# Attention and a routed mixture of 32 masked experts: rows gathered by inverted slot numbers, the expert weight in PSUM, unread matmuls at three places

### What is the reference?

```python
x = x + attention(layernorm(x), Wq, Wk, Wv, Wo, bo)
z = layernorm(x)
probs = softmax(z @ router_w.T)                   # 32 experts
gate, expert = max(probs), argmax(probs)          # one expert per token
w = clip(round(weight / 0.5), -1, 1) * scale[:, None]
x = x + gate * (z @ (w * expert_masks[expert]).T)
```

### What does the change do?

- Rows lie in a DRAM table in token order (normalised row, residual row); 128 spare zero rows follow. No row is scattered by slot, and the clearing of the slot area (12 loads of 2 MB) goes.
- For each token `match_slot` is a one-hot of its number among its expert's tokens, and `match_value` its expert's one-hot times the token number and times the gate. 16 accumulated matmuls turn them into the token and the gate of every slot. GpSimd gathers with these tokens, six experts ahead, and scatters the results with the same index.
- The rounded and scaled weight is written to PSUM (four banks of `score_ps`), its three steps behind the last normalisation; `y` uses the two `work` banks instead of four of `score_ps`.
- The masks come in other groups: 18 buffers, and the last five preloads wait until the second gather has landed.
- Unread matmuls: 48 transposes of the identity at the start, two 512-column products ahead of six of the last eight output tiles, 24 ahead of the first expert.
- The low part of the last output weight moves from GpSimd to VectorE.

```diff
@@ TensorE
+            def match(part):
+                first, n = ((0, NT), (NT, 4), (NT + 4, 4))[part]
+                if part < 2:
+                    pe.wait_ge(matched_pool, 2 * part + 2)
+                pe.wait_ge(matched_dve, 4 if part == 2 else 1)
+                for t in range(first, first + n):
+                    last = mm(match_ps, match_slot[:, t, :], match_value[:, t, :, :].rearrange("p a e -> p (a e)"),
+                              start=t == 0, stop=t == TILES - 1, skip_group_check=True)
                 if part == 2:
+                    last.then_inc(slots_matched, 1)
...
                     elif kind == "out":
+                        if h == HEADS and n > 1:
+                            spin(score_ps[:, 1, 512:1024], 2)
                         project_out(i, h - 1, n)
...
             pe.wait_ge(ident_in_place, 16)
+            for _ in range(48):
+                nc.tensor.transpose(score_ps[:, 1, 0:P], ident[:, :], ident[:, :])
...
+            def spin(dst, n):
+                for _ in range(n):
+                    mm(dst.rearrange("p (a n) -> p a n", a=4), ones_bf[:, :],
+                       ones_bf[:, :].rearrange("p (a n) -> p a n", a=1).to_broadcast([P, 4, P]), start=True, stop=True)
...
+            pe.wait_ge(bank_read, EMPTIED[JOB[(HEADS, "rk", 2)]])
+            spin(work[:, 1, :], 24)
             turn_rows(0)
@@ SyncE
             load_masks(len(free[2]))
-            sp.wait_ge(rows_sent[0], 16 * NT)
+            sp.wait_ge(bank_filled, JOB[LOGITS_JOB[3]] + 1)
+            sp.wait_ge(late_stored, 32)
+            sp.wait_ge(row_landed[1], 16)
             load_masks(len(free[3]))
-            sp.wait_ge(rows_sent[1], 16 * NT)
-            for e in range(ROW_BUFS):
-                load_rows(e)
...
+            load_masks(E - n_masks)
@@ VectorE
+            v.scalar_tensor_tensor(out=weight_ps.rearrange("p (c n) -> p c n", c=DC),
+                                   in0=weight_t[:, :].rearrange("p (c n) -> p c n", c=DC), scalar=ROUND,
+                                   in1=scale_t[:, :].rearrange("p (a n) -> p a n", a=1).to_broadcast([P, DC, D]),
+                                   op0=ALU.subtract, op1=ALU.mult).then_inc(weight_step, 1)
...
             def apply_mask(e):
                 dve.wait_ge(mask_in[e % n_masks], 16 * (e // n_masks + 1))
-                v.tensor_tensor(mask[e % n_masks][:, :], mask[e % n_masks][:, :], weight_t[:, :], ALU.mult
+                v.tensor_tensor(mask[e % n_masks][:, :], mask[e % n_masks][:, :], weight_ps, ALU.mult
                                 ).then_inc(weighted, 1)
...
+            dve.wait_ge(slots_matched, 1)
+            v.scalar_tensor_tensor(out=slot_token[:, :], in0=match_ps[:, 0:E], scalar=float(NO_TOKEN),
+                                   in1=spare[:, :].to_broadcast([P, E]), op0=ALU.add, op1=ALU.min).then_inc(placed, 1)
+            v.tensor_copy(slot_gate[:, :], match_ps[:, E:2 * E]).then_inc(placed, 1)
@@ GpSimd
-            def send_row(t):
-                src = early_rows[:, t, :] if t < NT else late_rows[:, t - NT, :]
-                p.indirect_dma_start(rows_d, bass.IndirectOffsetOnAxis(ap=slot_i[:, t:t + 1], axis=0), src, None
-                                     ).then_inc(rows_sent[t // NT], 16)
+            def gather(e):
+                if e >= ROW_BUFS:
+                    pool.wait_ge(y_added, e - ROW_BUFS + 1)
+                i = e % ROW_BUFS
+                p.indirect_dma_start(row_in[i][:, :], None, rows_d,
+                                     bass.IndirectOffsetOnAxis(ap=slot_token[:, e:e + 1], axis=0)
+                                     ).then_inc(row_landed[i], 16)
...
+            for e in range(ROW_BUFS):
+                gather(e)
             for e in range(E):
                 j = e % Y_BUFS
-                pool.wait_ge(idx_set, e + 1)
                 pool.wait_ge(y_added, e + 1)
-                p.indirect_dma_start(out_rows, bass.IndirectOffsetOnAxis(ap=out_idx[j][:, :], axis=0), y[j][:, :],
+                p.indirect_dma_start(out_rows, bass.IndirectOffsetOnAxis(ap=slot_token[:, e:e + 1], axis=0), y[j][:, :],
                                      None, bounds_check=B * T - 1, oob_is_err=False).then_inc(y_out[j], 16)
+                if e + ROW_BUFS < E:
+                    gather(e + ROW_BUFS)
```

More of the change, by code:

```diff
@@ L31 @@
 ROUND = 1.5 * 2.0 ** 23
[L34 to L38, removed]
+ROW = 2 * D
 NO_TOKEN = 2 * B * T
-CLEARED = 512
 UNITS = [
@@ L123 @@
         + [(HEADS, "r2", t) for t in range(NT + 5, TILES)]
-        + [(HEADS, "rk", 1), (HEADS, "lg", 3), (HEADS, "lt", 3), (HEADS, "rk", 2)])
+        + [(HEADS, "rk", 1), (HEADS, "lg", 3), (HEADS, "lt", 3), (HEADS, "mt", 0), (HEADS, "mt", 1), (HEADS, "rk", 2),
+           (HEADS, "mt", 2)])
 BANKED = ("q", "k", "v", "sum", "out", "ln", "r2", "lg", "lt", "rk")
 BY_ACT = ("r2", "lg")
-JOBS = PRELUDE + [(h, *s) for h in range(HEADS + 1) for s in steps(h) if s[0] in BANKED] + TAIL
+JOBS = (PRELUDE + [(h, *s) for h in range(HEADS + 1) for s in steps(h) if s[0] in BANKED]
+        + [job for job in TAIL if job[1] in BANKED])
 JOB = {job: i for i, job in enumerate(JOBS)}
@@ L172, in w_done, with block_kernel @@
     return JOB[(batch * H + n // 2 * 2 * REP, "v", NT // 2 - 1)] + 1
-ROW_BUFS, Y_BANKS, Y_BUFS = 6, 4, 4
-def block_kernel(nc, x, w, wo, bo, cosines, sines, negslopes, reach_near, reach_far, ident_in, token_in, past_in,
-                 expert_ids_in, earlier_in, empty_rows, router, weight, scale, masks, rows_d, x1_token_d, out):
+ROW_BUFS, Y_BANKS, Y_BUFS = 6, 2, 4
+def block_kernel(nc, x, w, wo, bo, cosines, sines, negslopes, reach_near, reach_far, ident_in, token_in, spare_in,
+                 slot_ids_in, expert_ids_in, earlier_in, empty_rows, router, weight, scale, masks, rows_d, out):
     ctx = ExitStack()
@@ L206, in block_kernel @@
         minus_half = sb("minus_half", [P, 1])
-        tokens = sb("tokens", [P, TILES, 2])
-        past = sb("past", [P, TILES])
+        tokens = sb("tokens", [P, TILES])
+        spare = sb("spare", [P, 1])
         stats = sb("stats", [P, NT, 6])
@@ L229, in block_kernel @@
         lowest = sb("lowest", [P, TILES])
-        slot_parts = sb("slot_parts", [P, 4, NT])
-        slot_i = sb("slot_i", [P, TILES], U32)
+        number = sb("number", [P, TILES])
+        gate = sb("gate", [P, TILES])
+        slot_ids = sb("slot_ids", [P, P])
+        slot_token = sb("slot_token", [P, E], U32)
+        slot_gate = sb("slot_gate", [P, E])
         counts = sb("counts", [P, E])
@@ L293, in block_kernel @@
         row_in = [sb(f"row_in{i}", [P, ROW]) for i in range(ROW_BUFS)]
+        match_value = at(place[0], "match_value", [P, TILES, 2, E])
         row_t = sb("row_t", [P, 2, D])
+        match_slot = at(place[0], "match_slot", [P, TILES, P])
         y = [sb(f"y{i}", [P, D]) for i in range(Y_BUFS)]
-        out_idx = [sb(f"out_idx{i}", [P, 1], U32) for i in range(Y_BUFS)]
+        out_idx = sb("out_idx", [P, 1], U32)
         odd = sb("odd", [P, 1])
         after = place[0]
-        second = base + NT * ACC * 4
-        free = [[e0 + 8192 * i for i in range(3)], [base, base + 8192], [after, after + 8192, second, second + 8192],
-                [early_at + 8192 * i for i in range(4)], [e1 + 8192], [e2 + 8192 * i for i in range(4)]]
+        second = base + NT * D * 4
+        free = [[e0 + 8192 * i for i in range(7)], [base, base + 8192], [after, after + 8192, second, second + 8192],
+                [e1 + 8192] + [e2 + 8192 * i for i in range(4)]]
+        assert e0 + 7 * 8192 <= e1
         assert after + 2 * 8192 <= end
@@ L312, in block_kernel @@
         work = ctx.enter_context(nc.psum_tensor("work", [P, 2, 512], F32))
-        y_ps = [score_ps[:, i // 2, i % 2 * 512:(i % 2 + 1) * 512] for i in range(Y_BANKS)]
+        weight_ps = score_ps[:, :, :].rearrange("p a n -> p (a n)")
+        match_ps, total_ps = ctx_ps[:, 1, 0:2 * E], ctx_ps[:, 0, 0:E]
         x_in = [sem(f"x_in{i}") for i in range(NT)]
@@ L338, in block_kernel @@
         route, route_exp = sem("route"), sem("route_exp")
-        acc_copied, early_in = sem("acc_copied"), sem("early_in")
-        rows_sent = [sem(f"rows_sent{i}") for i in range(B)]
+        early_stored, late_stored = sem("early_stored"), sem("late_stored")
+        matched_pool, matched_dve = sem("matched_pool"), sem("matched_dve")
+        slots_matched, counted, placed = sem("slots_matched"), sem("counted"), sem("placed")
         weight_in, weight_step = sem("weight_in"), sem("weight_step")
@@ L355, in block_kernel @@
         wo_rows = wo.rearrange("(h d) n -> h d n", d=DH)
-        x1_token_rows = x1_token_d.rearrange("(t p) n -> p t n", p=P)
-        over = SLOTS // P
-        PICK, SLOT = 8, (10, 8, 9)
+        table = rows_d[0:B * T].rearrange("(t p) n -> p t n", p=P)
+        PICK, SLOT = 7, (5, 3, 3)
         ROUTED = [i * PICK + sum(SLOT[:i]) for i in range(4)]
@@ L419, in _ @@
                 if h == 0:
[L420 to L423, removed]
```

(146 more changed lines are left out.)

127 lines of the change are left out of this document (49 added, 78 removed).

### Where does the old version spend its time?

The page is one execution under the profiler, slowest core; times in us unless marked ns, Lnnn a source line. Parts: engine busy times, 40 slices in busy tenths (PEclk is TensorE's granted clock), DMA queues, the critical chain, the costliest instruction groups (busy, mean ns, idle before and its releaser), DMA issues. The chain is left out here.

```text
span 1222.8 us, 15881 instructions
## 1 busy us (share of the span) xinstructions
PE 1118.8 (91%) x5519; PEld 890.7 (73%) x5519; DVE 940.3 (77%) x1262; ACT 651.6 (53%) x865; POOL 848.2 (69%) x822
## 2 busy tenths in 40 slices
PE   4979999999999998899999999999999987459996
PEld 3868888888888886788888888888787765124443
DVE  7668888885888996758888888589886689457773
ACT  3366666664665676555666666466576553212110
POOL 3398887785878885678888778687786546315553
PEclk9989999999999998999999999999999989769998
DMA  5022224314133200010200001100100029989951
GB/s 190 18 86 87 96 87 143 109 26 155 51 127 110 84 21 18 18 29 16 100 27 18 26 18 27 36 9 18 35 18 10 9 78 372 394 345 418 404 198 46
DMA packets 34255, 124.64 MB, mean 102 GB/s; under 512 B 5239, under 2 KB 5623, under 8 KB 29184
## 3 DMA queue, kind: packets, MB, share of 16 engines
q1 hardware_dynamic: 29168, 110.93, 25.6%
q0 software_dynamic: 4864, 12.63, 2.8%
q10 hardware_dynamic: 144, 0.07, 0.0%
HBM read 106.77 MB, written 44.17 MB: 123 GB/s over the span
## 5 line engine op out<-in xcount | busy, mean ns | idle before, releaser
L1344 POOL TENSOR_TENSOR psums<-psums,probs 128x512 f32<-128x512 f32 (+3 forms) x256 | 264.9, 1035 | 77.1 <-ACT probs L751 62.7
L748 ACT ACTIVATE probs<-probs 128x1024 f32<-128x1024 f32 (+1 forms) x160 | 155.9, 974 | 182.9 <-DVE probs L983 182.2
L989 DVE TENSOR_TENSOR p_lo<-probs,p_hi 128x1024 fp32r<-128x1024 f32 (+1 forms) x160 | 191.9, 1199 | 25.2 <-ACT p_hi L761 24.6
L1030 DVE SCALAR_TENSOR_TENSOR acc<-work,rinv,acc 128x512 f32<-128x512 f32 x248 | 179.7, 745 | 32.8 <-PE work L496 32.1
L761 ACT ACTIVATE p_hi<-probs 128x1024 fp32r<-128x1024 f32 (+1 forms) x160 | 155.0, 969 | 70.7 <-POOL probs L1334 52.0
L751 ACT ACTIVATE probs<-probs 128x1024 f32<-128x1024 f32 (+1 forms) x160 | 156.2, 976 | 5.2
L494 PE MATMUL work<-xt_hi,w_hi 128*128 128x512 f32 x320 | 130.2, 407 | 8.4 <-DVE xt_lo L1011 5.5
L494 PE MATMUL ctx_ps<-p_hi,v_hi 128*128 128x512 f32 (+3 forms) x384 | 131.5, 342 | 6.6 <-DVE p_lo L989 6.3
L494 PE MATMUL work<-wo_hi,ctx_hi 128*128 128x512 f32 x256 | 112.7, 440 | 23.3 <-DVE acc L1030 8.5
L494 PE MATMUL score_ps<-q_hi,k_hi 128*128 128x512 f32 (+3 forms) x384 | 133.6, 348 | 0.3 <-POOL k_lo L1322 0.3
L495 PE MATMUL ctx_ps<-p_lo,v_hi 128*128 128x512 f32 (+3 forms) x384 | 133.7, 348 | 0.0
(11 more groups left out here) (151 smaller groups left out, 2444.0 us busy)
## 6 DMA issues: line engine op xcount, KB each, us to landing
mask<-masks_dram SPq DMA_DIRECT2D x32, 1024.0 KB, 15.4
rows_scratch<-empty_rows_dram SPq DMA_DIRECT2D x12, 2056.0 KB, 8.5
row_in<-rows_scratch SPq DMA_DIRECT2D x32, 514.0 KB, 8.3
w_in<-w_dram SPq DMA_DIRECT2D x45, 256.0 KB, 2.7
wo_in<-wo_dram SPq DMA_DIRECT2D x32, 256.0 KB, 2.7
early_rows<-acc SPq DMA_DIRECT2D x1, 2064.0 KB, 9.7
acc<-x_dram SPq DMA_DIRECT2D x8, 256.0 KB, 5.3
acc<-x_dram SPq DMA_DIRECT2D x1, 2048.0 KB, 8.4
```

The source lines that it names most:

```text
L748: f(probs[:, s, 0:w_], probs[:, s, 0:w_], ACT.Tanh, scale=1.0 / (TANH_CAP * DH ** 0.5)).then_inc(tanhed, 1)
L989: v.tensor_tensor(p_lo[:, s, 0:w_], probs[:, c % P_SLOTS, 0:w_], p_hi[:, s, 0:w_].bitcast(F32), ALU.subtract).then_inc(p_split_lo, 1)
L1030: v.scalar_tensor_tensor(out=to, in0=work[:, i % 2, :], scalar=rinv[:, t:t + 1], in1=tile, op0=ALU.mult, op1=ALU.add).then_inc(bank_read, 1)
L1344: p.tensor_tensor(sums, sums, a, ALU.add).then_inc(p_added, 1)
```

### What were the times without the change?

| | before |
|---|---|
| median of 3 runs, us | 1223.76 |
| profiled execution, us (span) | 1224.74 (1222.8) |
| busy, TensorE / VectorE / ScalarE / GpSimd | 91% / 77% / 53% / 69% |
| granted TensorE clock, mean | 0.968 |
| granted clock 1040 to 1060 / 1060 to 1080 us | 0.76, 0.92 / 0.50 |
| TensorE busy 1060 to 1080 us | 0 |
| TensorE busy 1100 to 1200 us | 98.6 of 100 |
| DMA busy share, 1020 to 1070 / 1100 to 1160 / 1160 to 1200 us | 1.02 / 1.01 / 0.54 |
| first 16 transposes of the opening (from 11.49 us) | 3.65 us |
| next 16 transposes (from 24.77 us) | 1.97 us |

### What happened to the run time?

About level: a run takes 0.41% less time than it did.

The kernel after takes 1218.3 us, the median of 20 runs (1215.9 to 1223.05), against 1223.76 before; the ratio is 0.9959, 95% interval 0.9948 to 0.9969. It is faster, by 0.4% where 1.9% was forecast. The profiled execution has a span of 1216.3 us against 1222.8.

A forecast was written before the change was run, and what follows sets the result against it. The prediction took TensorE to bound attention and, at 3.88 us an expert, the experts' stage. An earlier start (19 us), a full-clock first expert (1.5 to 2) and a warmed opening (about 1) were summed to 22 to 23 us: 1201 us, 1194 to 1209.

The forecast's parts named there:

- the first expert starts 19 us earlier: Start of the experts' stage: with rows gathered from a table, TensorE starts at about 1066.5 instead of 1085.4, 19 us earlier.
- the first expert runs at full clock: First expert: matmuls that took 4.74 us and transposes that took 1.11 run at full clock, worth 1.5 to 2 us.
- warming the opening gives about 1 us: Opening: its 16 transposes, 3.65 us cold and 1.97 later, are warmed, which gives about 1 us.
- GpSimd's two issues for each expert fit: Experts' stage: with the weight in PSUM, two indirect-transfer issues, 0.96 us each beside a PSUM-reading operation, fit into 3.88 us.
- The other side: Experts' stage: mask product still blocks GpSimd, 4.7 us an expert, 150 us for 32, end near 1227; slower was given 0.04.
- TensorE therefore stays the bound: Experts' stage: as GpSimd's two issues fit, TensorE's 3.88 us an expert still sets the pace for 32 experts.
- no masks in the way: Routed end: gathers straight from a table wait behind no mask loads, where the last scatter waited 15.08 us before.

### Why was the prediction wrong?

The main cause: the mask loads and the gathers share the DMA engines, each in a queue of its own, packet for packet (822 to 822 in 20 us), and a packet of the masks' queue is 7.3 KB to 2.85 KB of GpSimd's. From about 1090 to 1120 us this left rows and results 117 GB/s, a gather took 20.7 us to land (median, 1090 to 1110 us), and an expert 5.8 us instead of 3.88. Loading each mask by four transfers in packets of 2 KB, with the same bytes, order and waits, brought the time from 0.9959 to 0.9842 of the kernel before (1218.3 to 1202.2 us); leaving the last 14 mask loads out brought it to 0.9857 (1205.0 us).

- **That the first expert starts 19 us earlier because the rows are gathered, not scattered and read back: right, a little less.** The slot index was ready at 1059.9 us (forecast 1060.5), and the first transposes of rows began at 1066.6 (forecast 1066.5). But the 1085.4 us that the forecast subtracted from is where the second expert's transposes began before the change; the first expert's began at 1084.15. Like for like the start came 17.6 us earlier, and the first expert ended 19.5 us earlier with the next gain counted in.
- **That the first expert runs at full clock behind the unread matmuls: right.** Its products took 3.44 us for 4.74 and its transposes 0.66 for 1.11. That is 1.75 us, inside the 1.5 to 2 forecast; without the unread matmuls the same expert took 1.4 us more.
- **That warming the opening gives about 1 us: not borne out.** The 16 transposes fell from 3.65 to 1.91 us, but they wait for VectorE, and the second half of the input was normalised at 23.50 us instead of 23.90. TensorE then stood still for 3.08 us ahead of the first projections, and these ran at the lower level, 0.63 us each, until 22.26 us; before the change until 20.05. ScalarE's work on attention's first scores began 0.4 us earlier than before the change (51.45 for 51.88), but at 51.12 in a kernel without the unread matmuls, so no part of that gain is shown to come from them.
- **That GpSimd's two issues for each expert fit: right.** With the weight in PSUM they took 1.01 and 0.97 us. The other side feared that the mask product would still hold GpSimd up: 2.05 each, 4.7 us an expert, an end near 1227 us. With the weight put back into SBUF and small mask packets, issues that began during a mask product were held up (stores 2.25 us, the first gathers 1.67 to 3.23), but only one of the two for each expert, and the kernel took 1207.5 us for 1202.2.
- **That TensorE therefore stays the bound: wrong, and this is the step that failed.** It was concluded from GpSimd's issue time alone. That there are "no masks in the way" of the gathers held for the first six, where masks were kept back, and was carried over to the other 26. In the kernel before, the DMA was already full (share 1.01 from 1100 to 1160 us), and the row loads all but kept up (one wait for a row load, near 1170 us, shows in its chain). They went through the masks' own queue, alternating with them. The change moved the rows to a queue of their own, where 822 packets of each queue moved in 20 us. TensorE idled 12.1 us. A paced kernel, whose mask loads wait for gathers, took 1205.5 us. That the shared queue is what had kept the row loads on time is read from the program and the traces; no run puts the rows back there.

With that one step mended the kernel took 1202.2 us (0.9842, or 1204.4 us of 1223.76), near the forecast of 1201. Part of that is luck. The forecast's own terms, 19, 1.5 to 2 and about 1, add up to 21.5 to 22 us and not to the 22 to 23 stated; the start and the first expert gave 19.5. The experts' stage with small packets is 2.2 us shorter than before the change (119.60 for 121.84), and the end behind the last product is 1.3 us longer; the forecast had neither.

The rival that five mask loads, now behind the second gather, start the DMA too late, was tried: with them ahead of the gathers the kernel took 1218.1 us. They shortened the later stall, and held the first result back by 8.6 us.

On the weight in PSUM: "SBUF — State Buffer" of the Trainium skill, section "Who interferes with whom", says that a VectorE instruction with two inputs in SBUF contends with a GpSimd instruction that reads SBUF, and one with at most one such input, outside the two-port modes, does not. The issues agree: a store out of SBUF took 2.09 us on average with both inputs of the mask product in SBUF and 1.01 with one in PSUM. A gather writes its rows to SBUF, but it takes its row numbers from there (`slot_token`), and one issued during such a product was held up too, 1.67 to 3.23 us for 0.93 to 1.19.

### What carries over to other kernels?

Where a stage fills the DMA, ask not only whether the bytes fit, but which queue each transfer is in and how large its packets are: a prefetch that is needed late, in large packets, takes the bandwidth from a small transfer that is needed now. Cut the prefetch into smaller transfers (1202.2 us here) or hold it back until the urgent one has landed (1205.5); larger packets for the urgent transfer are a third way, not tried here. Moving a transfer to another queue gives up its place in the order of the old one.

### What did the runs show of the hardware that was not expected?

- Two queues with work moved the same count of packets, 822 and 822 in 20 us, and so shared the bytes 72 to 28. With mask packets of 2 KB the DMA moved 397 GB/s instead of 417, and the gathers landed in 7.2 us instead of 20.7.
- With the mask product reading two operands in SBUF, a GpSimd issue that began during the product, store or gather, ended only 0.8 to 1.1 us behind the product's end (2.25 us for a store; 3.23, 1.67, 1.88 and 1.90 for the first four gathers, the end of each of the four products in a row put at a quarter of their 8.90 us). A gather that began ahead of the product took its usual 0.96.
- 48 transposes ahead of the opening did not keep the clock up: after 3.08 us without work on TensorE the first projections ran at the lower level again, 0.63 us a matmul for 0.39 later.
